# Two of four chunks of the sum D*h + x_conv computed by GpSimd instead of VectorE

### Which function is being tuned?

```python
xc = conv1d_causal(x_inner, conv_w) + conv_b          # 512 channels, 4 taps
x_conv = silu(xc)
dt = softplus(B_ssm @ dt_proj_w.T + dt_proj_b)
alpha = sigmoid(mean(dt))                             # one per token
h = alpha * h + (1 - alpha) * x_conv                  # scan over the tokens
y = h * D_param + x_conv                              # the sum that is moved
y = y * silu(z)                                       # the gating
out = y @ out_proj_w.T
```

### What does the change do?

Of the four chunks, 0 and 1 (`Y_POOL = 2`) lose their yv operation on DVE. POOL computes it in two operations instead, a multiplication by the column `neg_d` and an addition of `xs`, each waiting for the one before, and then gates the chunk. It waits for the scan of the chunk, and, from group 1 on, for the previous group's output projection (`a_out_done`), as the buffer `yv` is reused. On DVE the wait for `a_out_done` in the last group moves behind the scans.

```diff
+        Y_POOL = 2
             def gated(g, par):
                 for c in range(KI):
-                    pool.wait_ge(S["a_y"], KI * g + c + 1)
+                    if c < Y_POOL:
+                        pool.wait_ge(S["a_scan"], KI * g + c + 1)
+                        if not isinstance(g, int) or g > 0:
+                            pool.wait_ge(S["a_out_done"], GB * g)
+                        pool.nop(nofuse=True)
+                        nc.gpsimd.tensor_scalar(yv[:, c, :], uu[:, c, :], neg_d[:, c:c + 1], None, ALU.mult)                             .then_inc(S["a_y_pool"], 1)
+                        pool.wait_ge(S["a_y_pool"], 2 * Y_POOL * g + 2 * c + 1)
+                        pool.nop(nofuse=True)
+                        nc.gpsimd.tensor_tensor(yv[:, c, :], yv[:, c, :], xs[par][:, c, :], ALU.add).then_inc(S["a_y_pool"], 1)
+                        pool.wait_ge(S["a_y_pool"], 2 * Y_POOL * g + 2 * c + 2)
+                    else:
+                        pool.wait_ge(S["a_y"], (KI - Y_POOL) * g + c - Y_POOL + 1)
                     nc.gpsimd.tensor_tensor(yv[:, c, :], yv[:, c, :], gz[par][:, c, :], ALU.mult) \
                         .then_inc(S["a_gated"], 1)
...
             ln_rstd(pool, 0, 2)
+            pool.wait_ge(S["neg_d_set"], 1)
             gated(0, 0)
...
                 scan_chunk(g, 1)
                 if has_next:
                     b_rest(g + 1)
-                if not has_next:
-                    dve.wait_ge(S["a_out_done"], GB * g)
-                y_chunk(g, par, 0)
                 if has_after:
                     xnT_rest(g + 2, par)
                 scan_chunk(g, 2)
-                y_chunk(g, par, 1)
                 scan_chunk(g, 3)
+                if not has_next:
+                    dve.wait_ge(S["a_out_done"], GB * g)
                 y_chunk(g, par, 2)
                 y_chunk(g, par, 3)
```

More of the change, by code:

```diff
@@ L211, in decoder_program @@
             a_nbias a_xp_done a_b_hi a_b_lo a_dt_done a_abs a_exp a_ln a_twice_relu a_sp_sum a_exp_a a_exp_a1 a_alpha
-            a_alpha_rows a_alpha_copied a_alpha_zeroed a_u a_scan a_y a_gated a_out_done a_resid
+            a_alpha_rows a_alpha_copied a_alpha_zeroed a_u a_scan a_y a_y_pool a_gated a_out_done a_resid
             b_prep b_prep_copied b_transposed b_xnT_ready b_q_done b_q_ready b_scores b_max b_top b_neg b_probs b_rcp b_std b_lin b_fold b_folded
```

### What did one profiled run look like?

How to read it: one execution, slowest core, us unless ns; L and a number is a source line. 1 busy time by engine, 2 the same in 40 slices (tenths; PEclk the granted TensorE clock), 3 DMA queues, 4 the chain that set the end, 5 groups by cost and what they waited for, 6 DMA issues and landing times.

```text
span 619.4 us, 13218 instructions
## 1 busy us (share of the span) xinstructions
PE 556.3 (90%) x3802; PEld 496.3 (80%) x3802; DVE 487.2 (79%) x1079; ACT 438.2 (71%) x975; POOL 274.5 (44%) x275
## 2 busy tenths in 40 slices
PE   3968998999989978999975979999999999999992
PEld 3646766767667766888865979999999999999991
DVE  2859999999998977588874886877778777777772
ACT  3788887878878655466623566887787887787780
POOL 3101340413404238266866556565455455455431
PEclk7899999999999979999996998999999999999997
DMA  9800000000000000378757456566556556556600
GB/s 289 264 2 0 1 1 2 0 0 0 0 1 1 1 2 17 103 222 273 222 198 247 159 195 215 171 189 219 188 186 211 192 177 216 193 181 205 204 15 1
DMA packets 44011, 76.83 MB, mean 124 GB/s; under 512 B 3295, under 2 KB 31456, under 8 KB 43844
## 3 DMA queue, kind: packets, MB, share of 16 engines
q1 hardware_dynamic: 40292, 66.80, 33.5%
q0 software_dynamic: 3408, 8.53, 3.7%
q10 hardware_dynamic: 272, 1.05, 0.5%
HBM read 66.76 MB, written 10.52 MB: 125 GB/s over the span
## 4 chain that ended last, share of the span: by engine, by line
PE 61%; ACT 12%; DVE 11%; issue 7%; POOL 4%; DMA 3%; ACTq 0%; DVEq 0%; POOLq 0%; SPq 0%
PE bank L864 21%; PE bank L887 6%; PE bank L889 6%; PE bank L888 6%; PE bank L649 5%; PE bank L592 4%; DVE xc L1211 4%; PE bank L595 2%; ACT xnA L928 2%; ACT sp L959 2%; ACT sp L954 2%; PE bank L735 2%; PE bank L641 2%; POOL expert_rows L482 2%; PE bank L849 1%
## 5 line engine op out<-in xcount | busy, mean ns | idle before, releaser
L864 PE MATMUL bank<-arena,w 128*128 128x128 f32 x1248 | 146.8, 276 | 0.6 <-ACT arena L1113 0.6
L864 PEld LDWEIGHTS bank<-arena,w 128*128 128x128 f32 x1248 | 143.9, 193 | 1.0 <-issue 1.0
L432 POOL TENSOR_TENSOR yv<-yv,gz 128x512 f32<-128x512 f32 x32 | 53.0, 1667 | 138.8 <-DVE yv L1236 138.8
L1617 DVE TENSOR_TENSOR w_lo<-w_sb,w_hi 128x1024 fp32r<-128x1024 f32 x78 | 96.6, 1240 | 13.1 <-ACT w_hi L1137 11.9
L1121 ACT ACTIVATE arena<-bank,lane_sb 128x128 f32<-128x128 f32 x234 | 68.9, 367 | 50.9 <-PE bank L864 46.5
L887 PE MATMUL bank<-w_hi,hT_hi 128*128 128x256 f32 x312 | 92.3, 296 | 1.7 <-DVE arena L1624 1.7
L889 PE MATMUL bank<-w_hi,hT_lo 128*128 128x256 f32 x312 | 88.9, 285 | 0.0
L888 PE MATMUL bank<-w_lo,hT_hi 128*128 128x256 f32 x312 | 88.8, 285 | 0.0
L1137 ACT ACTIVATE w_hi<-w_sb 128x1024 fp32r x78 | 82.8, 1063 | 0.6 <-issue 0.6
L533 POOL DMA_INDIRECT layer_out<-arena,scatter_cols x39 | 39.6, 1016 | 96.9 <-DVE arena L1632 87.4
L1211 DVE SCALAR_TENSOR_TENSOR xc<-bank,lane_sb,xc 128x508 f32<-128x508 f32 (+2 forms) x96 | 64.6, 737 | 9.8 <-ACT xc L934 9.6
(11 more groups left out here) (194 smaller groups left out, 1111.3 us busy)
## 6 DMA issues: line engine op xcount, KB each, us to landing
w<-in_w_t SPq DMA_DIRECT2D x39, 1024.0 KB, 5.3
w_sb<-in_w_t SPq DMA_DIRECT2D x8, 1024.0 KB, 7.7
x_flat<-expert_rows SPq DMA_DIRECT2D x39, 132.0 KB, 2.1
x_flat<-in_x SPq DMA_DIRECT2D x1, 3072.0 KB, 15.1
arena<-in_ctx_t SPq DMA_DIRECT2D x8, 256.0 KB, 3.3
arena<-in_ctx SPq DMA_DIRECT2D x8, 256.0 KB, 3.1
expert_rows<-arena SPq DMA_DIRECT2D x1, 1056.0 KB, 7.5
uu<-in_in_w_t ACTq DMA_DIRECT2D x1, 1024.0 KB, 7.4
```

The costliest lines, as they stand in the source:

```text
L864: mm = matmul(hidden_bank(par, half)[:, f * P:(f + 1) * P], w1_now[k][:, d * F + at:d * F + at + P], xT_d[:, d, :], start=(d == 0), stop=( ...
L1617: v.tensor_tensor(w2_lo[par][:, fs, :], split(w2_sb[:, bass.ds(e * (KF * D) + half * 4 * D, 4 * D)], 4), w2_hi[par][:, fs, :], ALU.subtrac ...
```

### How fast was the old version?

| what | before |
| --- | --- |
| median of 3 runs | 620.84 us (619.55 to 621.29) |
| profiled execution | 621.44 us, span 619.4 us |
| DVE busy | 487.2 us (79% of the span) |
| POOL busy | 274.5 us (44% of the span) |
| PE busy | 556.3 us (90% of the span) |
| DVE busy, 100 to 120 us | 19.43 of 20 us |
| POOL busy, 100 to 120 us | 7.45 of 20 us |
| yv operation on DVE, 128x512, median | 741 ns (718 to 1720) |
| gating operation on POOL, 128x512, median | 1742 ns (1288 to 2148) |
| output projection of one group to the next's, at alpha_rows | 97.14, 123.10, 149.07 us |

### What did the forecast say?

A ring without the y operations was taken to bound the 26 us groups; POOL's later end costs 2 to 3 us over six groups plus 0.6 us in each of groups 6 and 7, about 3.7 us: 624.5 us, range 617.5 to 631.

### Did it help?

Run time went up by 2.3%.

The changed kernel takes 635.12 us (633.9 to 637.69, 4 runs) against 621.07 us for the kernel before on the same chip: a ratio of 1.0231, with a 95% interval of 1.0202 to 1.0261. It is slower by 14 us; 3.7 us had been forecast. TensorE's clock doesn't explain the difference: two runs of the changed kernel with a mean granted clock of 0.961 took 633.9 and 634.82 us, and the profiled run of the kernel before, also with 0.961, took 621.44 us.

The account below looks back on a forecast made before the run.

Parts of the forecast that it names:

- The first step: First stage: a ring without the y operations fills most of a 26 us group; removing two, 0.74 us each, buys DVE idle time.
- The second step: First stage: POOL computes rstd after gating; DVE's bias needs it and stands ahead of four taps, with 0.3 us of room.
- The third step: POOL's multiplication 1.3 us, addition and gating 1.67 us each, for two chunks, then two gatings: end at 118.8 us, 0.6 us later.
- The fourth step: Groups 6 and 7: the 0.6 us delay counts in full, as gating in group 6 is on the chain and the projection waits.
- The other side: POOL's operations near their shortest, done by about 116.5 us; last two groups give back 3 us: 618 us; 0.19 for faster by over 0.3%.

### Why was the prediction wrong: right direction, a quarter of the size?

The main cause: in each group of the first stage the time from the end of the first scan to the end of the last gating on POOL became 1.9 us longer (13.9 us against 12.0), as POOL now has two y operations for each of two chunks in it, and the output projection and the next layernorm's rstd wait for its end. The time that DVE was relieved of was worth nothing. With both y operations taken from DVE and given to nobody the kernel took 622.92 us (ratio 1.0014 to the kernel before, interval 0.9979 to 1.005); with POOL computing them it took 635.12 us (1.0231).

1. The first step said that the y operations of chunks 0 and 1 lie off the ring, the closed chain of waits that sets the time of a group, so that DVE gets idle time and the kernel nothing. Right. Removing them alone left the time from one group to the next at 25.96 us, against 25.97. DVE was busy 97% of a window in that stage, and yet its load didn't set the pace. Beyond that, its busy time fell by 2.6 us only; with the operations given to nobody it fell by 14.9 us. Its other operations ran slower beside the busier POOL (the third and fourth scan took 1.38 and 2.24 us where they had taken 1.34 and 1.21).

2. The second step said that POOL ends later, and that DVE's bias, which needs the rstd that POOL computes last, has 0.3 us of room. Right as a mechanism: DVE waited 1.2 to 1.5 us in each of five loop groups, 6.8 us in all, which it hadn't done before. With a plain reciprocal on DVE in place of POOL's rstd the kernel took 630.02 us (1.0093). In the loop that gave back only 0.25 us of the 1.5 us a group, as the output projection, which stands ahead of the alphas' matmuls on PE, waits for the same gating (1.87 us). The forecast had named only the first of these two waits for the loop.

3. The third step said that POOL's chain ends 0.6 us later. This is the step that failed. The multiplication by a column had been sized at 1.3 us, from a 256-column operation with a mean of 714 ns. It took 2.29 us in the mean. The row used was the cheap one of two: the next operation in the FFN stage, of the same form and on the same 256 columns, took 1.61 us in the mean. The first one mostly took 0.55 us (median), as at 444.13 us, where DVE's subtraction of two tensors in SBUF began after it (444.42); the second took 1.85 us (median), as at 444.84 us, in the middle of that subtraction. So one operand of the sum was taken from rows in which DVE was mostly not yet in the way. Even in an undisturbed place the 512 columns took 1.56 us, and not 1.3. The other terms, 1.67 us for an addition or a gating, were a little too large (1.35 and 1.47). In the group shown, the two multiplications account for 2.2 us more than forecast, the additions and the last two gatings for 1.2 us less, and the hand-offs for 0.25 us more. Together POOL's lag was 1.9 us instead of 0.6 us, less the little room 1.5 us a group instead of 0.3 to 0.5 us; at the alphas of group 6 that is 8.6 us instead of 2 to 3 us.

4. The fourth step said that in the last two groups the delay of 0.6 us counts in full. For group 6 that is right, wrong in size: from the first scan to the last gating it took 13.4 us instead of 11.0, and the projection fell back by a further 2.2 us. For group 7 it didn't hold. Its gating ended 3 us before its projection began, and PE didn't wait for it; the further 1.7 us of its projection fall into a stretch (250 to 255 us) in which PE had a granted clock of 0.50 against 1.00 in the kernel before, and in which four matmuls took 3.49 us instead of 1.99. Whether the longer wait in group 6 brought the slower clock on isn't shown. With the last two groups put back on DVE the kernel took 630.07 us (1.0122), so these two carry about 6.8 us (4 to 9.6), nearly half of the loss, against 1.2 us forecast. The profiled runs of the two kernels show 2.4 us of it at the projection of group 6; at the first expert matmul they are 3.7 us apart, of which 1.1 us were there before group 6. The rest wasn't traced.

5. The other side, 618 us if POOL's operations ran near their shortest, didn't come. A gating beside the scans took 2.08 us and one beside the statistics about 1.25 us. Worked out from the shortest durations (1.56 us for a multiplication, 1.27 us for an addition or a gating), the chain would be 2 x 4.1 + 2.5 + about 0.6 us of hand-offs = 11.3 us, shorter than before. That is an estimate and wasn't run; it suggests that the lag comes from the two engines being in each other's way rather than from the count of operations.

The loss isn't proportional to the work moved. With one chunk on POOL instead of two it was 3.5 us (625.36 us, ratio 1.0056), a quarter: the first chunk fits where POOL had waited for DVE, the second doesn't. And right behind POOL's chain stands a second limit. Written with a broadcast tensor the multiplication took 1.74 us, and DVE didn't wait for POOL in the loop any more, but the kernel took 636.58 us (1.0234): DVE's third and fourth scan now took 2.21 and 2.00 us and its y operations 1.73 us in the mean, and its own work from the first scan to the bias grew from 13.4 to 14.8 us. So in the changed kernel as it is the waits for POOL carry the loss, and a remedy on POOL alone that costs DVE time gives nothing back. That the loop would be whole again with both waits gone and DVE undisturbed was not shown with the y operations on POOL.

### What carries over to other kernels?

When work moves to a half-idle engine, add up that engine's own chain, from its new first release to the last thing anybody waits for, and compare its end with the room there; the busy share (44% here) doesn't tell it. Take the price of an operation from rows in which the neighbour engine is as busy as it will be, since the same form cost 0.71 us in the mean in one place and 1.61 us in another. Look at what the operation does to the neighbour as well: with the operations given to nobody DVE was busy 14.9 us less, with POOL computing them only 2.6 us less. And look for every wait that ends on that chain: taking away one of two gave back 0.25 of 1.5 us a group.

### What did the runs show of the hardware that was not expected?

On POOL the multiplication of 128x512 f32 by a column of scalars, with one tensor read, was slower than the addition of two tensors: 1.56 us against 1.27 us at their shortest, 2.3 us against 1.31 us at the median. One that began at 247.78 us in the changed kernel, while DVE read from PSUM and then idled, took the 1.56 us.

POOL and DVE slow each other in some pairs of operations and not in others. Beside DVE's scans, which read two tensors from SBUF, a gating took 2.08 us, and the fourth scan 2.24 instead of 1.21 us; beside DVE's layernorm statistics, one input each, three gatings took 3.76 us together, and the four statistics 1.40 us, as before (1.39). The Trainium skill, page "GPSIMD Engine Reference", section "Key points", says that GpSimd shares its SBUF interfaces with VectorE and contends with DVE instructions that have two SBUF inputs. The trace agrees, with 2.08 us against 1.25 us. When the multiplication was given a second tensor input (the broadcast column), it became shorter itself, 1.74 us, and DVE's y operations went from 1.00 to 1.73 us in the mean: the kernel as a whole gained nothing (636.58 us).
